# The value bias as a product over 128 array rows instead of 33

## The edit

`bias_rows` and the stationary `ones_r` grow from 33 to 128 partitions, so that the bias product contracts over 128 rows. `bias_rows` is filled with zeros once, ahead of the semaphore that ends the setting of constants; the copy of the bias into it is held to the first 33 rows. The matmul's own line is unchanged.

```diff
-        bias_rows = sb("bias_rows", [BR, HID], F32R)
-        ones_r = sb("ones_r", [BR, P], F32R)
+        bias_rows = sb("bias_rows", [P, HID], F32R)
+        ones_r = sb("ones_r", [P, P], F32R)
...
             dve.memset(ones_r[:, :].bitcast(F32), 1.0)
             dve.memset(lnb_pair[:, :], 0.0)
             dve.memset(rel_bias[:, :], MASKED)
+            dve.memset(bias_rows[:, :].bitcast(F32), 0.0)
             dve.memset(bias_raw[:, :], 0.0).then_inc(consts_set, 1)
...
             dve.tensor_copy(bias_rnd[:, :], bias_sum[:, :])
-            dve.tensor_copy(bias_rows[:, :], bias_sum[:, :]).then_inc(bias_added, 1)
+            dve.tensor_copy(bias_rows[0:BR, :], bias_sum[:, :]).then_inc(bias_added, 1)
```

## The computation

```python
def _L0_attn_ref(x, ln_g, ln_b, W_h, b_h, ...):
    normed = _layernorm(x, ln_g, ln_b)
    hid = jax.nn.silu(normed @ W_h + b_h)
    v, gate = (hid[..., :HID], hid[..., HID:])        # HID = 256
    ...
    quad_out = jnp.einsum('bgij,bgje->bgie', attn, vg)
    lin_kv = jnp.einsum('bgnd,bgne->bde', lin_k, vg) / n
    ...
    out = gate * (quad_out + lin_out)
    return out @ W_out + b_out + x
x = x + _layernorm(_L0_attn_ref(_layernorm(x), ...))
x = x + _layernorm(_L0_ffn_ref(_layernorm(x), ...))
```

## The kernel as it stood

| what | value |
|---|---|
| median of 3 runs | 324.69 us |
| span of the profiled execution | 324.5 us |
| TensorE busy | 304.2 us (94%), 1560 matmuls |
| VectorE, ScalarE, GpSimd busy | 247.2, 180.1, 129.8 us |
| mean granted TensorE clock | 0.955 of full speed |
| chain that ended last, TensorE's share | 82% |
| bias product of `project_v` (L329) | 32 matmuls, 378 / 382 / 579 ns min / median / max |

### One profiled run, no edit

One profiled execution on the slowest core, in us unless ns is written; L12 is line 12 of the kernel. 1 busy time (PEld: TensorE's weight loads), 2 busy tenths in 40 slices (PEclk: granted clock), 3 DMA queues, 4 the chain that ended last, 5 costly groups with the idle time before them and its releaser, 6 DMA issues.

```text
span 324.5 us, 5002 instructions
## 1 busy us (share of the span) xinstructions
PE 304.2 (94%) x1560; PEld 250.3 (77%) x1560; DVE 247.2 (76%) x684; ACT 180.1 (56%) x292; POOL 129.8 (40%) x159
## 2 busy tenths in 40 slices
PE   6997874999999999999999999999999999999992
PEld 4685763888788879888888878887888888877991
DVE  4699596588589867897588858886789857776764
ACT  2449070455635574466555573557446655567791
POOL 2578244323264333713473325433471344311522
PEclk9589589699999999999999999999999999999998
DMA  5800002001010010201020101001020002000011
GB/s 158 353 2 1 2 0 67 2 1 34 2 50 15 0 32 0 65 0 32 0 65 0 32 0 45 20 0 32 0 65 0 0 0 65 2 0 0 3 32 32
DMA packets 13999, 9.81 MB, mean 30 GB/s; under 512 B 898, under 2 KB 13060, under 8 KB 13988
## 3 DMA queue, kind: packets, MB, share of 16 engines
q1 hardware_dynamic: 13600, 9.45, 9.4%
q10 hardware_dynamic: 388, 0.22, 0.2%
HBM read 7.57 MB, written 2.10 MB: 30 GB/s over the span
## 4 chain that ended last, share of the span: by engine, by line
PE 82%; DVE 10%; issue 3%; ACT 2%; POOL 2%; DMA 1%; POOLq 0%; DVEq 0%; ACTq 0%; SPq 0%
PE bank L399 25%; PE bank L402 24%; PE bank L375 6%; PE bank L385 5%; PE bank L329 3%; PE bank L349 2%; DVE x_hat L751 2%; PE bank L326 2%; PE bank L362 2%; PE bank L358 2%; DVE x_norm L751 1%; PE bank L464 1%; PE bank L393 1%; PE bank L308 1%; DVE head_t L791 1%
## 5 line engine op out<-in xcount | busy, mean ns | idle before, releaser
L648 ACT ACTIVATE gelu_t<-bank,vec 128x512 f32<-128x512 f32 (+1 forms) x72 | 47.2, 656 | 52.0 <-PE bank L402 51.7
L399 PE MATMUL bank<-h_hi,ffn_hi 128*128 128x512 f32 (+1 forms) x180 | 66.8, 380 | 0.0
L402 PE MATMUL bank<-h_lo,ffn_hi 128*128 128x512 f32 (+1 forms) x180 | 64.8, 369 | 0.0
L399 PE MATMUL bank<-g_hi,ffn_hi 128*128 128x512 f32 (+1 forms) x144 | 52.0, 371 | 0.0
L402 PE MATMUL bank<-g_lo,ffn_hi 128*128 128x512 f32 (+1 forms) x144 | 51.6, 369 | 0.0
L640 ACT ACTIVATE silu_h<-bank,vec 128x512 f32<-128x512 f32 (+1 forms) x36 | 23.0, 641 | 34.0 <-PE bank L402 34.0
L399 PEld LDWEIGHTS bank<-h_hi,ffn_hi 128*128 128x128 f32 x180 | 33.8, 188 | 7.1 <-issue 1.0
L402 PEld LDWEIGHTS bank<-h_lo,ffn_hi 128*128 128x128 f32 x180 | 33.9, 188 | 5.2
L1093 POOL TENSOR_SCALAR h_hi<-silu_h 128x512 fp32r<-128x512 f32 (+1 forms) x36 | 26.4, 733 | 25.3 <-DVE silu_h L860 25.3
L880 DVE TENSOR_TENSOR h_lo<-gelu_t,h_hi 128x512 fp32r<-128x512 f32 (+1 forms) x36 | 26.7, 758 | 12.8 <-ACT h_hi L650 12.7
L399 PE MATMUL bank<-x1t_hi,ffn_hi 128*128 128x512 f32 (+1 forms) x72 | 29.6, 416 | 5.0 <-issue 4.6
(11 more groups left out here) (128 smaller groups left out, 621.0 us busy)
## 6 DMA issues: line engine op xcount, KB each, us to landing
ffn<-in_ffn_w SPq DMA_DIRECT2D x5, 512.0 KB, 9.4
x_res<-in_x SPq DMA_DIRECT2D x8, 256.0 KB, 2.9
x_in<-in_x SPq DMA_DIRECT2D x7, 256.0 KB, 2.8
out_x<-y_out SPq DMA_DIRECT2D x7, 256.0 KB, 2.4
att<-in_att_w SPq DMA_DIRECT2D x1, 320.0 KB, 4.3
ffn<-in_ffn_w SPq DMA_DIRECT2D x1, 256.0 KB, 9.9
out_x<-y_out SPq DMA_DIRECT2D x2, 128.0 KB, 1.8
hot<-in_one_hot ACTq DMA_DIRECT2D x1, 128.0 KB, 3.1
```

The costliest lines, as they stand in the source:

```text
L399: pe.matmul(ps, ffn_hi[:, w], hi, start=start, stop=False)
L402: return pe.matmul(ps, ffn_hi[:, w], lo, start=False, stop=stop)
L648: act.activation(gelu_t[:, m, s], bank[b0 + m][:, s], ACT.Gelu, scale=col(scale + m))
```

## On the chip

Run time went down by 3.1%.

| | before | after |
|---|---|---|
| median | 325.12 us (4 runs, 324.5 to 327.65) | 314.87 us (4 runs, 313.6 to 316.13) |
| ratio, 95% interval | 1 | 0.969 (0.965 to 0.9729) |
| profiled execution: its span | 324.5 us | 312.1 us (its time is 314.17 us) |
| bias product, median duration | 382 ns | 281 ns |
| step of the loop, `z_t` transpose to the next one | 35.24 us | 33.87 us |

The kernel is faster by 10.2 us at the medians. The profiled spans differ by more, 12.4 us. Ratios are those on record, taken over executions in the fast state alone (one of the four of the kernel with paired bias products, 323.46 us, is left out as slow), and differ a little from the quotients of the medians printed beside them. The step is the distance from the first `z_t` transpose to the sixth, divided by five: (263.48 - 87.30) / 5 before, (250.91 - 81.58) / 5 after.

A forecast was written before the change was run, and what follows sets the result against it. The prediction took TensorE to bound the loop: 24 bias products at 0.40 us save 9.6 us, less 0.6 us of new waits, 9.0 us in all, giving 315.7 us, between 314.3 and 318.2.

The forecast's parts named there:

- the switch of the stationary: Rival at the bias product: the gap comes from this, not the row count; 324.9 us; time within 0.3% given chance 0.05.
- That TensorE bounds the loop: In the loop TensorE is busy 210.00 of 210.00 us, so distances between matmul starts sum to the stage's time.
- That all of the extra distance around the bias product goes: Four products from L327 to L327 take 0.86 us, against 0.46 us at 0.115 each; the 0.40 us excess goes.
- The sum in the loop: 24 bias products in six steps, 0.40 us each, save 9.6 us; less 0.6 us of new waits, 9.0 us.
- The waits: In the loop, linear scores wait for GpSimd's heads and z transposes follow its scaling: 0.1 us a step, 0.6 in all.
- That the eight products ahead of the loop are worth nothing: Bias products of chunks 0 and 1 run early, where waits go mostly through VectorE; counted as nothing.
- That the zero fill costs nothing: The new memset at the start lies ahead of the first load's landing at 4.2 us, so it costs nothing.

## Looking back

### Why the prediction was right

**The main cause.** The kernel went from 325.12 to 314.87 us mainly because TensorE, in the loop, no longer goes from products over 128 rows to a product over 33 rows and back: 8.2 of the 10.2 us lie there. Each such trip cost about 0.38 us (from a second product of a tile to that of the next 0.86 us before, 0.48 us after), spread over the distances to the bias product, behind it, and behind the product that follows. Three runs show that it is the trip: with 65 rows the kernel took 314.9 us, as with 128; with 64 rows 323.82 us, as before (ratio 0.9995, 0.9952 to 1.0037); and with 33 rows but the bias products of two tiles next to each other, which halves the trips and keeps the number of 33-row products, it took 319.39 us (ratio 0.9807, 0.9721 to 0.9894), and the excess was 0.38 us for the pair. The rival that the prediction named, that the gap comes from the switch of the stationary, is ruled out by the first of these: with 65 rows the stationary is switched as often, and the gap is gone.

The Trainium skill, TensorEngine Tiling (Array Packing), Tiling Modes, states that changing the tiling mode "drains the TensorE" and lists row tilings of 32 and 64 beside the full 128. These runs agree with it, if a plain product over 33 or 64 rows counts as such a tiling: the cost lies at the changes, and the limit between 64 and 65 rows. What happens inside the array no row shows.

**That TensorE bounds the loop: right.** It is busy for 200.00 of 200.00 us in the loop after, at a granted clock of 1.00, the higher of its two levels, 2.4 GHz. So the distances between its starts add up to the time.

**That all of the extra distance around the bias product goes: right.** Four products, from the second of one tile to the second of the next, take 0.48 us instead of 0.86 us, and the bias product starts as close to its neighbours as they to each other.

**The sum in the loop, 24 x 0.40 us less 0.1 us a step, 9.0 us: somewhat too large.** The step fell from 35.24 to 33.87 us, 1.37 us, and six steps make 8.2 us. Two terms were off. The excess of a trip is 0.38 us and not 0.40 us, because the prediction took 0.115 us for a full product and 0.12 us is measured; that is 0.08 us in the four products of a step. And the last of the four is followed by the transposes of `z_t`, the output of the feed-forward network, and not by another tile: the distances to it, behind it and over the four transposes fell from 0.21 + 0.31 + 0.50 us to 0.12 + 0.21 + 0.46 us, which is 0.06 us less than the others gained, the wait set apart. The waits were sized right, at 0.1 us a step, but of the two that were foreseen only one came: the transposes wait about 0.09 us for ScalarE's scaling (the prediction's words read as if it were GpSimd's), while the linear scores start 0.14 us after GpSimd's heads are done. Together, 4 x 0.38 - 0.06 - 0.09 us make the 1.37 us.

**That the eight products ahead of the loop are worth nothing: not borne out.** The prediction counted nothing because the chain of waits goes mostly through VectorE there. But that chain, in the kernel before, also has the bias products of the second half of chunk 1, ahead of the loop, on it (start us, us, what):

```profile
38.02 0.51 PE bank L329
38.53 0.51 PE bank L326
```

TensorE had stood idle for 2.83 us shortly ahead of them, and from 36 to 40 us the granted clock was 0.60, so partly at the lower of its two levels (1.2 GHz). The eight products of that half took 2.59 us before, to the start of the next group, and 2.72 and 2.45 us in the profiles with 64 rows and with paired bias products (clocks 0.65 and 0.50); in the three profiles with 65 or 128 rows they took 1.04 us each, at 1.00. Two trips at the higher level would account for about 0.8 of these 1.4 to 1.7 us; the rest goes with the clock, and why the clock differs was not isolated. With 128 rows in the eight bias products alone, and 33 in the loop, the kernel was faster by 0.43% (0.02% to 0.83%), 1.4 us, and the loop began 2.2 us earlier in the profiles of kernels with more than 64 rows there than in those with fewer. So the start gains something; how much stays open. The measured 10.2 us less the loop's 8.2 us leave 2.0 us for it; against the 19 later executions of the kernel before (324.17 us) the gain is 9.3 us, and 1.1 us are left. The loop was taken 0.8 us too large and the start 1 to 2 us too small; that 315.7 us came within 0.8 us of the median is therefore partly luck.

**That the zero fill costs nothing: no cost was seen, but the reason was incomplete.** The prediction looked at the first load's landing alone. The semaphore behind the fill also releases TensorE's first products: they start at 2.33 us instead of 2.06 us in all four profiles with the fill, and in those with 64 and 65 rows the fill, 0.27 us long, lies on the chain that ended last. The run with 64 rows has the fill and no gain in the loop, and it took 323.82 us against 324.17 us; its interval leaves room for at most 1.2 us.

### What to carry to other kernels

On an engine that is busy all the time, read the distance from start to start around each odd product and not its duration: here about 0.38 us stood on each small product of the loop, and a list of groups by line showed for them only a mean of 394 ns, like that of many others. Where a product with few contraction rows stands alone among full ones, pad it with zeros, here to at least 65 rows, if the array is otherwise fed without a gap. Where it cannot be padded, put such products next to each other: that gave about half of the loop's gain here.

### What the runs showed of the hardware

- 64 and 65 contraction rows differ by 0.38 us a product between full products (0.86 us against 0.48 us for four products), and 65 and 128 do not differ (0.48 us both).
- Each change of row count delays the product behind it and the next one by about 0.1 us each: 0.21, 0.22, 0.21 and 0.22 us around two bias products side by side, where 0.12 us is usual.
- The weight load is not what differs: it takes 183 ns (median) for 33 rows and 188 ns for 128. The Trainium skill, TensorE: Matmul & The Clock Gate, LDWEIGHTS (loading the stationary operand), says that the row count does not matter for it, and the trace agrees to within 5 ns.
- The first 57 us are not alike in the profiles. The granted clock of TensorE in the windows from 10 to 20 us and from 20 to 30 us (last figures: clock, DMA share, GB/s) was partly at the lower of its two levels (1.2 GHz) in other places before than after:

```profile
10.00:20.00 10.00, 10.00 (x30) 7.02 (x30) 8.48 (x22) 5.26 (x8) 8.02 (x8) 0.57 0.53 216
20.00:30.00 10.00, 9.72 (x57) 8.04 (x57) 9.79 (x13) 7.20 (x10) 7.10 (x4) 1.00 0.00 1
```

```profile
10.00:20.00 10.00, 8.43 (x59) 7.35 (x58) 9.36 (x19) 6.14 (x11) 9.22 (x9) 1.00 0.52 209
20.00:30.00 10.00, 4.85 (x14) 3.73 (x13) 8.55 (x15) 3.79 (x5) 4.69 (x3) 0.66 0.01 2
```

The first fence is before, the second after; in its window at 0.66 TensorE was busy for only 4.85 of 10 us. The 19 runs of the kernel before spread over 4.8 us, while the steps of the loop repeat within 0.02 us (122.55, 157.78, 193.01 us for its transposes). So a difference ahead of the loop is not to be read from one pair of traces: here the pair showed 3.2 us at the loop's first product, and 4.4 us by the first transposes of `z_t` (5.7 us less one step's 1.37 us), while the timed run showed 1.4 us.
